# Clearing transfers, the first unit's rope and unread products in a one-core attention and mixture-of-experts kernel

**Trace summary.** The page is one execution under the profiler, slowest core; times in us unless marked ns, Lnnn a source line. Parts: engine busy times, 40 slices in busy tenths (PEclk is TensorE's granted clock), DMA queues, the critical chain, the costliest instruction groups (busy, mean ns, idle before and its releaser), DMA issues. The chain is left out here.

```text
span 1053.9 us, 19296 instructions
## 1 busy us (share of the span) xinstructions
PE 971.2 (92%) x6486; PEld 684.4 (65%) x6486; DVE 767.0 (73%) x2238; ACT 684.1 (65%) x1731; POOL 713.2 (68%) x614
## 2 busy tenths in 40 slices
PE   2869999999999999999999999999999867999980
PEld 2546676667666766676667666666766545999980
DVE  4658878877888788878888888798789643444435
ACT  4548867886878687858886878688678612333323
POOL 4757776787777777877887788778877612555561
PEclk9789999999999999999999999999999987999995
DMA  4950000010000000000100000000100102444417
GB/s 152 322 161 22 22 32 11 25 36 29 27 24 27 29 26 24 33 23 26 36 27 27 26 26 27 29 24 28 36 19 25 43 12 69 119 122 134 132 55 249
DMA packets 62242, 60.98 MB, mean 58 GB/s; under 512 B 11143, under 2 KB 46254, under 8 KB 61888
## 3 DMA queue, kind: packets, MB, share of 16 engines
q1 hardware_dynamic: 57536, 52.12, 15.7%
q0 software_dynamic: 4608, 7.62, 2.2%
HBM read 40.26 MB, written 21.31 MB: 58 GB/s over the span
## 5 line engine op out<-in xcount | busy, mean ns | idle before, releaser
L620 DVE CUSTOM_DVE_ANT_0 bank_s<-bank_s,hidden 128x128 f32<-128x128 f32 (+3 forms) x512 | 239.7, 510 | 94.0 <-PE bank_s L880 93.5
L741 ACT ACTIVATE prob<-bank_s,negm 128x128 f32<-128x128 f32 (+3 forms) x512 | 263.3, 523 | 10.0 <-DVE negm L620 10.0
L451 POOL TENSOR_TENSOR swp<-sc,sinw 128x512 f32<-128x512 f32 x128 | 162.3, 1289 | 107.2 <-DVE sc L693 107.2
L880 PE MATMUL bank_s<-qkT 64*128 64x128 f32 (+3 forms) x1024 | 209.0, 485 | 0.0
L430 POOL TENSOR_TENSOR rot<-rot,swp 128x512 f32<-128x512 f32 x128 | 171.7, 1362 | 45.4 <-DVE rot L655 44.1
L921 PE MATMUL bank_t<-ident,prob 128*128 128x128 f32 x1280 | 189.9, 279 | 4.9 <-DVE probT L599 4.0
L444 POOL TENSOR_TENSOR rstd<-ssv,half 128x16 f32<-128x16 f32 x64 | 186.8, 2919 | 5.0
L764 ACT ACTIVATE raw<-bank_m 128x384 f32<-128x384 f32 x248 | 121.5, 490 | 98.7 <-PE bank_m L902 98.6
L921 PEld LDWEIGHTS bank_t<-ident,prob 128*128 128x128 f32 x1280 | 143.2, 141 | 35.7 <-DVE probT L599 20.5
L942 PE MATMUL bank_o<-probT,raw 128*64 128x512 f32 (+3 forms) x1024 | 154.1, 444 | 7.6 <-DVE outT L609 7.0
L942 PEld LDWEIGHTS bank_o<-probT,raw 128*64 128x64 f32 x1024 | 68.8, 138 | 106.8 <-issue 89.2
(11 more groups left out here) (138 smaller groups left out, 1595.9 us busy)
## 6 DMA issues: line engine op xcount, KB each, us to landing
invT<-inverse SPq DMA_DIRECT2D x128, 128.0 KB, 2.8
w<-in_w SPq DMA_DIRECT2D x32, 256.0 KB, 2.9
packed<-empty SPq DMA_DIRECT2D x10, 516.0 KB, 5.8
xe<-packed SPq DMA_DIRECT2D x16, 322.5 KB, 3.6
results<-empty SPq DMA_DIRECT2D x8, 512.0 KB, 6.7
inverse<-rinvT SPq DMA_DIRECT2D x256, 1.0 KB
rows<-results SPq DMA_DIRECT2D x16, 256.0 KB, 5.3
x<-in_x SPq DMA_DIRECT2D x8, 256.0 KB, 2.8
```

Of the source, the lines that this page charges most:

```text
L451: last = g.tensor_tensor(out=dst[:, :, :, lo:lo + D // 2], in0=src[:, :, :, hi:hi + D // 2], in1=tab[:, :, None, lo:lo + D // 2].to_broadc ...
L620: v.tensor_tensor_reduce(out=bank_s[:, q % 2, h, 0:(q + 1) * P], in0=bank_s[:, q % 2, h, 0:(q + 1) * P], in1=hidden[:, T - (q + 1) * P:T], ...
L741: return a.activation(prob_tile(h, q), bank_s[:, q % 2, h, 0:(q + 1) * P], ACT.Exp, scale=-1.0, bias=negm[:, q, h:h + 1], accum_out=psums[ ...
L880: last = t.matmul(bank_s[:, q % 2, h, 0:keys], qkT[D * h:D * h + D, par, 0, q * P:keys], qkT[D * h:D * h + D, par, 1, 0:keys], start=True, ...
```

**Timings so far.**

| | before |
|---|---|
| median of 3 runs | 1057.36 us |
| profiled execution's own time | 1055.64 us |
| its span | 1053.9 us |
| mean granted TensorE clock | 0.964 |
| TensorE matmul busy | 971.2 us (92%) |
| VectorE busy | 767.0 us (73%) |
| ScalarE busy | 684.1 us (65%) |
| GpSimd busy | 713.2 us (68%) |

**Computes.**

```python
# x: (8, 512, 128)
def layer(x):
    h = layernorm(x)
    q, k, v = split_heads(h @ wqkv.T)            # 16 heads of 64
    q, k = rope(rmsnorm(q, q_norm_w)), rope(rmsnorm(k, k_norm_w))
    attn = softmax(where(causal, q @ k.T * 64 ** -0.5, -inf))
    x = x + merge_heads(attn @ v) @ wo.T
    h = layernorm(x)
    vals, idx = top_k(h @ router_w.T + router_b, 2)
    gates = softmax(vals)
    # each expert takes its first 640 tokens; packed is zero where no token goes
    packed = zeros(16 * 640 + 1, 128).at[slot].set(repeat(h, 2))
    out = gelu(packed @ w1 + b1) @ w2 + b2       # per expert
    return x + sum_k(gates_k * kept_k * out[slot_k])
```

**Modification.** The clearing transfers are issued two per unit behind that unit's invT transfers (units 0 to 8), and the first experts' weights behind unit 10's. Unit 0's rope runs on VectorE alone, while GpSimd goes on with unit 1's `rstd`; for this the sums of squares of units 0 and 1 are both made in step -2, and ScalarE's copies of the weights of pairs 2 to 7 move from before the steps into step -1. The split of the weights (`w_lo`) in step n becomes that of pair n + 3 instead of n + 4. TensorE gets unread matmuls at its very start (12) and in step -1 ahead of unit 0's transposes (36), and at the start of the experts' stage they become 10 instead of 6.

```diff
@@ SyncE @@
-                sp.wait_ge(s_empty, 2)
-                for i in range(SLOTS // fill_rows):
-                    sp.dma_start(packed[...], empty[:, :, :]).then_inc(s_fill, 16)
-                for i in range(TOPK * TOKENS // fill_rows):
-                    sp.dma_start(results[...], empty[:, :, 0:C]).then_inc(s_fill, 16)
-                (b1, b2, and w1, w2 of experts 0 and 1)
+                def fill(i):
...
+                def load_first_experts():
...
                 for u in range(UNITS):
...
                         sp.dma_start(invT[D * h:D * h + D, par, :], ...).then_inc(s_invT, 16)
+                    for i in range(FILLS_A_STEP * u, min(FILLS_A_STEP * (u + 1), fills)):
+                        fill(i)
+                    if u == NP + 2:
+                        load_first_experts()
@@ GpSimd @@
-                    if has_unit(step, 1):
-                        wait(pool, s_sin, n + 2)
+                    if has_unit(step, 1) and n >= 0:
+                        wait(pool, s_sin, n + 1)
...
                     if has_unit(step, 2):
                         wait(pool, s_ss, n + 3)
+                        if n == -1:
+                            pool.wait_ge(s_rstd, 1)
...
+                        if n == -1:
+                            pool.wait_ge(s_sc, 1)
                         g.tensor_tensor(out=rstd[:, :], ...)
-                    if has_unit(step, 2):
+                    if has_unit(step, 2) and n >= -1:
                         wait(pool, s_sc, n + 3)
+                        if n == -1:
+                            pool.wait_ge(s_first, 2)
@@ VectorE @@
+                def first_rope():
+
+                    dve.wait_ge(s_sc, 1)
+                    for lo, hi in ((0, D // 2), (D // 2, 0)):
+                        v.tensor_tensor(out=by_head(swp)[:, :, :, lo:lo + D // 2], in0=by_head(sc)[:, :, :, hi:hi + D // 2],
+                                        in1=table(sinw)[:, :, None, lo:lo + D // 2].to_broadcast([P, 8, 2, D // 2]), op=ALU.mult)
+                    for w in range(2):
+                        v.tensor_tensor(out=by_head(rot)[:, 4 * w:4 * w + 4], in0=by_head(sc)[:, 4 * w:4 * w + 4],
+                                        in1=table(cosw)[:, 4 * w:4 * w + 4, None, :].to_broadcast([P, 4, 2, D]),
+                                        op=ALU.mult).then_inc(s_cos, 1)
+                    for w in range(2):
+                        half_tiles = slice(2 * w, 2 * w + 2)
+                        dve.wait_ge(s_cos, w + 1)
+                        v.tensor_tensor(out=rot[:, half_tiles, :], in0=rot[:, half_tiles, :], in1=swp[:, half_tiles, :],
+                                        op=ALU.add).then_inc(s_first, 1)
...
-                    if n + 4 < NP:
-                        split_weights(n + 4)
+                    if -1 <= n < NP - 3:
+                        split_weights(n + 3)
...
-                    if has_unit(step, 1):
+                    if has_unit(step, 1) and n >= 0:
...
+                    if n != -1:
+                        squares_out(n + 2)
+                    if n == -2:
+                        dve.wait_ge(s_ssv, 1)
+                        squares_out(1)
...
+                    if n == -2:
+                        first_rope()
@@ ScalarE @@
-                for p in range(2, NP):
-                    a.activation(w_hi[:, p, :], wqkv[:, p, :], ACT.Copy).then_inc(s_whi, 1)
...
+                    if n == -1:
+                        for p in range(2, NP):
+                            a.activation(w_hi[:, p, :], wqkv[:, p, :], ACT.Copy).then_inc(s_whi, 1)
@@ TensorE @@
+                def warm_up(count):
+
+                    for i in range(count):
+                        t.matmul(bank_t[:, 0, 0:P], ident[:, :], ident[:, :], start=True, stop=True)
+
+                warm_up(12)
...
-                        if i == 0 and n < 5:
-                            pe.wait_ge(s_wlo, n + 3 if n < 4 else NP)
+                        if i == 0 and n < NP - 2:
+                            pe.wait_ge(s_wlo, n + 3)
...
-                        wait(pe, s_rope, n * 2 + (3 + w))
+                        if n < 0:
+                            pe.wait_ge(s_first, w + 1)
+                        wait(pe, s_rope, n * 2 + (1 + w))
...
+                    if n == -1:
+                        warm_up(36)
                     qk_transposed(0)
@@ TensorE, experts @@
                 pe.wait_ge(s_late, 1)
-                for i in range(6):
+                for i in range(10):
                     t.matmul(bank_h[:, 1, 1, :], ident[:, :], x[:, 0:TPB, :].rearrange("p a c -> p (a c)"),
```

More of the change, by code:

```diff
@@ L34 @@
 LAG = 2
+FILLS_A_STEP = 2
 LAST_SENT = (0, 1, 2, 5, 8)
@@ L260, in build @@
         s_rope = sem("s_rope")
+        s_first = sem("s_first")
         s_qkTp = sem("s_qkTp")
@@ L328, in _ @@
                                  x_tiles[:, bass.ds(b, 1), :, :].rearrange("p b t c -> p (b t) c")).then_inc(s_x, 16)
-                sp.wait_ge(s_empty, 2)
-                for i in range(SLOTS // fill_rows):
-                    sp.dma_start(packed[i * fill_rows:(i + 1) * fill_rows, :].rearrange("(p r) c -> p r c", p=P),
-                                 empty[:, :, :]).then_inc(s_fill, 16)
-                for i in range(TOPK * TOKENS // fill_rows):
-                    sp.dma_start(results[i * fill_rows:(i + 1) * fill_rows, :].rearrange("(p r) c -> p r c", p=P),
-                                 empty[:, :, 0:C]).then_inc(s_fill, 16)
@@ L338, in _ @@
[L338 to L344, removed]
+                def fill(i):
+                    if i == 0:
+                        sp.wait_ge(s_empty, 2)
+                    if i < SLOTS // fill_rows:
+                        sp.dma_start(packed[i * fill_rows:(i + 1) * fill_rows, :].rearrange("(p r) c -> p r c", p=P),
+                                     empty[:, :, :]).then_inc(s_fill, 16)
+                    else:
+                        i -= SLOTS // fill_rows
+                        sp.dma_start(results[i * fill_rows:(i + 1) * fill_rows, :].rearrange("(p r) c -> p r c", p=P),
+                                     empty[:, :, 0:C]).then_inc(s_fill, 16)
@@ new lines, in load_first_experts @@
+                def load_first_experts():
+                    for dst, src in ((b1[:, :], b1_in),
+                                     (b2[:, :, :].rearrange("p e c -> p (e c)"),
+                                      b2_in.rearrange("(a e) c -> a (e c)", a=1).to_broadcast([P, E * C]))):
+                        sp.dma_start(dst, src).then_inc(s_b, 16)
+                    for e in range(2):
+                        sp.dma_start(w1[:, e, :], w1_in[e]).then_inc(s_w1[e], 16)
+                        sp.dma_start(w2[:, e, :, :], w2_in[e].rearrange("(c p) n -> p c n", p=P)).then_inc(s_w2[e], 16)
@@ L610, in attended, with squares_out @@
                                         op=ALU.mult).then_inc(s_outT, 1)
+                def first_rope():
[12 more added lines that the diff above has]
+                                        op=ALU.add).then_inc(s_first, 1)
                 for step in attention_steps():
                     n, b = step.number, step.batch
+                    def squares_out(u):
+                        if u < UNITS:
+                            wait(dve, s_sq, u + 1)
+                            v.tensor_reduce(out=ss[:, :], in_=qk_heads(sq), axis=AX.X, op=ALU.add).then_inc(s_ss, 1)
                     def peaks(q):
@@ L669, in _ @@
                     peaks(2)
-                    if has_unit(step, 2):
-                        wait(dve, s_sq, n + 3)
-                        v.tensor_reduce(out=ss[:, :], in_=qk_heads(sq), axis=AX.X, op=ALU.add).then_inc(s_ss, 1)
+                    if n != -1:
[3 more added lines that the diff above has]
+                        squares_out(1)
                     if step.at(0):
@@ L691, in _ @@
                         wait(dve, s_rstd, n + 3)
-                        wait(dve, s_sin, n + 2)
+                        wait(dve, s_sin, n + 1)
                         v.tensor_tensor(
```

**Effect.** Change in run time: -1.5%.

| | before | after |
|---|---|---|
| median | 1057.23 us (4 runs, 1056.25 to 1057.6) | 1041.7 us (4 runs, 1038.3 to 1042.81) |
| ratio after to before | | 0.985 (95% interval 0.9837 to 0.9863) |
| profiled execution's own time | 1055.64 us | 1042.02 us |
| its span | 1053.9 us | 1040.3 us |
| mean granted TensorE clock | 0.964 | 0.976 |

The kernel is 15.5 us faster by the medians; the two profiled executions lie 13.6 us apart. The traces account for those; the other 1.9 us are in no trace.

A forecast was written before the change was run, and what follows sets the result against it. TensorE is nearly always busy in the 64 attention steps, so gains come only in the first three steps and at the expert stage's start: 19.8 us less 1.3 gives 18.5 us, so 1038.9 us, between 1033.5 and 1044.5.

The forecast's parts named there:

- The wait behind the queue: Third step, 22.3 us: clearing transfers spread two per unit end VectorE's 8.7 us wait; about 12.5 us, 9.8 us gained.
- The rival of spreading: Nine units: reciprocals without slack behind a clearing pair lose up to 3.6 us each; about 1070 us; slower: 0.03.
- The sum: Whole kernel: 4.8 + 3 + 9.8 + 2.2 = 19.8 us gained, less 1.3 us for clearing pairs in the way: 18.5 us.
- The earlier first scores: First unit: rope on VectorE, weight copies moved; scores start near 25.5 instead of 30.34 us, about 4.8 us gained.
- The first step at full clock: First step, 14.0 us: 36 unread products fill TensorE's idle time; about 11 us, 3 us gained.
- The experts' start: Start of expert stage: four more unread products last until the tokens land and return about 2.2 us.

**Why the prediction came true, and which of its terms did not.**

The time was forecast at 1038.9 us, within 1033.5 to 1044.5, and it is 1041.7 us. The main cause is the order of SyncE's queue: with that part of the change alone the kernel took 1047.73 us against 1056.18 us of the kernel before beside it, 8.5 of the 15.5 us. The change as a whole is another 6.0 us faster than that kernel. Of these, 3.9 us are there when the tenth unit (step 9) begins, from the start of TensorE's work, and they exist only once the queue is cleared; about 0.7 us belong to the experts' start; where the rest lies no experiment here shows.

**The wait behind the queue (forecast 9.8 us).** The forecast was that VectorE's wait for the reciprocals would go once they no longer stood behind the bulk. Right: the third step fell from 22.3 to 12.2 us, and in the kernel with the transfers alone step 9 began 10.1 us earlier. That is more than the 8.7 us of the wait, as TensorE, idle for 7.0 us of it, came back at half clock: its next 16 products took 4.54 instead of 2.37 us. Where the forecast said the reciprocals stood behind 18 clearing transfers, it named only part of the queue: with those 18 back in front and only the first experts' weights and biases left late, VectorE waited 6.9 us; with the weights in front as well it waited 14.9. SyncE issued until 59.5 us, 5.5 us of that for the weights and biases. The Trainium skill says in "DMA: Bandwidth & Descriptors", section "Queues, rings and completion order", that descriptors on each engine's ring are consumed in order. The trace agrees: in the kernel before, the four transfers of 1 KB issued from 59.53 us behind the weights let the transfers that wait for them go only at 66.32 us, 6.8 us later, where the same two starts are 2.3 us apart in the changed kernel, with none of the bulk ahead.

**The rival of spreading (each pair of clearing transfers delays a unit by up to 3.6 us).** It did not happen. The reciprocals of unit 1, the first with a pair of clearing transfers ahead of them, were sent back at 59.7 us and took about 2.9 us to land, while VectorE used them at 67.5: about 5 us of slack. Steps 6, 7 and 8, with clearing transfers beside them, take 11.62, 11.35 and 11.34 us, before 11.63, 11.36 and 11.35. The sum took off 1.3 us for such steps, and a loss of 1.1 us is there, in steps 3 to 5; that the two figures are close is luck, as the reason was another. Half of the loss (12.58 instead of 12.10 us in step 5) is also in every other kernel with VectorE's rope and the moved weight copies, two of them with all 18 clearing transfers in front, and in neither of the two kernels with spread transfers and the old rope (12.11): it belongs to the new order of the work, not to the transfers. The rest is in steps 3 and 4, and its cause stays open. The kernel before ran step 3 in 11.36 us right after its stall, as did the one with the clearing transfers bunched, while kernels without a stall take 11.8. But the kernel with all of the start and the old queue had the longest stall and took 11.69 us, and 11.84 us in step 4, so work caught up during the stall does not explain it alone.

**The earlier first scores (4.8 us).** The forecast was that the first unit's rope on VectorE alone would start the first scores at 25.5 us. Over-sized: 3.2 us in the profiled execution, where they start at 27.11 us. In three other kernels with the same start they come at 25.68, 25.97 and 27.14 us, so 25.5 was the good case. What differs is the clock of the first projections: in the two early ones a product of 384 columns took 0.33 us from the first on, in the two late ones 0.53 us for the first 3 us. And the rope did not do it alone: with it but without the unread products the first scores came at 28.83 us.

**The first step at full clock (3 us).** The forecast was that 36 unread products ahead of the first transposes would keep TensorE's clock up through the first step. It is 2.1 us (13.99 to 11.87), and step 1 gave 0.4 back: from 34 to 38 us TensorE was busy for only 1.17 and 1.16 of each 2 us, the clock fell shortly before 38 us, and it was at 0.50 from 38 to 40 us. The mechanism is right as far as this execution goes: without the unread products the first step took 13.98 us at a clock of 0.50. But it can't be counted on. In the kernel with all of the start and the old queue the clock fell at about 26.8 us in spite of the products, and the first step took 13.74 us.

The step that failed is the adding up. The sum treated the rope's move and the unread products as two terms of their own. Alone, each is worth next to nothing by step 9 (its scores begin at 137.71 and 137.44 us against 137.76 with neither); together they are worth 3.9 us (133.87). With the rope shared as before, the unread products ran out 2.08 us ahead of the first transposes and the clock was down when the scores began; without the products, VectorE's rope handed its first scores to a TensorE at half clock. That the two need each other rests on one trace of each kernel and on the whole times, 1045.55 and 1046.39 us against 1041.7; that the gap of 2.08 us is what brought the clock down is not shown. The Trainium skill's page "TensorE: Matmul & The Clock Gate", section "What's actually happening", has it that "the default state is throttled, and activity releases the throttle". The windows of the start agree: from 20 to 30 us 0.50 after the idle stretch without products, 1.00 in the changed kernel with them.

**Terms that add up over the queue's wait.** The sum also counted the start and the queue side by side. That holds only with the queue cleared: with all of the start and the old queue the kernel took 1057.23 us, nothing gained, since the reciprocals landed when the queue let them, and VectorE's wait grew from 8.7 to 14.9 us. The forecast of the time held because the change has both parts, and because its range had room: of the 10.0 us that it counted for the start and the experts, the traces of the two kernels show about 5.5.

**The experts' start (2.2 us).** Four more unread products at the start of the experts' stage were to keep the clock up. This is the term that was mis-sized most: about 0.7 us, as means over traces with 6 and with 10 unread products, and even that is not to be seen in the whole time (1041.42 us in one run with 6, 1041.7 us with 10). The forecast took it that TensorE would keep its full clock if it were busy until the tokens land. The ten did last until 866.9 us, 0.64 us ahead of the tokens' transposes, but these are only five products in 0.77 us, and then TensorE waits 2 us for VectorE to split the tokens; the clock fell at about 870.6 us, as the first products of the expert began, and the half-clock stretch was still more than 3 us long.

**What to carry to other kernels.**

In this kernel the wait for a small transfer came from all that its queue had accepted before it, clears and early loads alike: put what the next step needs in front, and give the bulk a place behind it. A wait that ends at a fixed time swallows every gain ahead of it, so remove it first and judge the other parts afterwards. Unread products and a shorter chain behind them may be one measure, not two: here neither paid by the tenth unit without the other. Whether the products hold the clock has to be read from the granted clock in windows of 1 or 2 us, and from more than one execution, since with the same products it fell 10 us earlier in one kernel of four.

**What the runs showed of the hardware that was not expected.**

The same 12 unread products gave two different clocks to the first projections. In the profiled execution of the changed kernel the granted clock was 0.66 from 10 to 15 us and a product of 384 columns took 0.53 us until about 13.6 us:

```profile
11.01 0.53 PE L950 MATMUL bank_s<-w_lo,xnT_hi 128*128 128x384 f32 x1
```

In the one with six products at the experts' start, with the same program up to there, the clock was 1.00 in that stretch and the product took 0.33 us:

```profile
11.21 0.33 PE L950 MATMUL bank_s<-w_lo,xnT_hi 128*128 128x384 f32 x1
```

Its first scores started at 25.97 instead of 27.11 us. How often either case comes was not measured. It may be part of why the four runs of the changed kernel spread over 4.5 us, but thirteen runs of the kernel before, taken beside the experiments, spread over 4.2 us as well.

The clock row of a window is no sure sign in this first stretch. In the kernel before it reads 1.00 from 10 to 15 us, and the products of 384 columns take 0.52 us there, as at half clock; from 14.9 us on they take 0.34. The durations are what to go by until the row first changes.

SyncE's issue time also grew with what it had queued. In the kernel before, ten transfers that clear `packed` were issued in 10.6 us and then eight that clear `results` in 14.2 us, 1.06 and 1.77 us each. Spread in pairs, two of the first kind took 1.06 us and two of the second 1.31 us, 0.53 and 0.66 us each.
